# The scan's products: added one by one by GpSimd, or six at a time in trees by VectorE

### What does this kernel compute?

```python
# u, dt: (256 channels, L=256); Bm, Cm: (L, 16); A: (256, 16)
for n in range(16):                       # one state
    dA  = exp(dt * A[:, n])
    h_n = scan(h * dA + dt * u * Bm[:, n])        # along time
y = sum over n of h_n * Cm[:, n] + D * u          # the sum that the change touches
out = y * silu(z)
```

### What does the change do?

The products of six states are kept in a slice of `w2` (columns 2752 and up, which the index load `id2` fills later). After states 5, 11 and 15 VectorE adds the kept ones pairwise in a tree (six: 768, 256 and 256 columns; four: 512 and 256) and adds the result to `y3` (256 columns). GpSimd's `scan_sum` is gone. The load of `id2`, and everything behind it in SyncE's queue, waits until the last of the three sums is in `y3`.

```diff
@@ -169,7 +169,7 @@
         conv, u3, dt3, du3, dBu, hs = (tS(2, S) for _ in range(6))
         dA = [tS(2, S) for _ in range(2)]
         xpad = tS(2, S + TAPS - 1)
-        prod = [sb(f"prod{i}", [P, 2, P]) for i in range(2)]
+
         y3 = sb("y3", [P, 2, P])
         xp = sb("xp", [XPR, S])
         bcr, dtl = xp[0:3 * BC, :], xp[3 * BC:XPR, :]
@@ -183,6 +183,8 @@
         mx_am, mx_s, mx_i = (sb(n, [P, 2, QP // BLK]) for n in ("mx_am", "mx_s", "mx_i"))
         w2 = sb("w2", [P, 2 * N2 + ND2])
         mx_c = w2[:, 0:QP]
+        PSLOT = 6
+        prods = w2[:, 2 * N2:2 * N2 + PSLOT * 2 * P].rearrange("p (s n) -> p s n", s=PSLOT)
         regT = sb("regT", [P, 3 * FF * KD // 2])
         tT = carve(regT)
         wgT0, wuT0, wdT0 = tT(KD, FF, dt=BF16), tT(KD, FF, dt=BF16), tT(FC, DIM, dt=BF16)
@@ -394,6 +396,7 @@
             idx = w2[:, :].bitcast(I32)
             for lo, name in ((0, "ig2"), (N2, "iu2")):
                 sp.dma_start(idx[:, lo:lo + N2].rearrange("p (k n) -> p k n", k=KD), a[name]).then_inc(ld_idx, 16)
+            sp.wait_ge(y_done, -(-NST // PSLOT))
             id2, full = idx[:, 2 * N2:].rearrange("p (c n) -> p c n", c=C2), INTER2 // P
             sp.dma_start(id2[:, 0:full, :], a["id2"][0:full * P, :].rearrange("(c p) n -> p c n", p=P)).then_inc(ld_idx, 16)
 
@@ -472,13 +475,6 @@
                 pool.tensor_copy(bc3[2 * BC:, :], bcr[2 * BC:, :]).then_inc(bc_done, 1)
                 pool.wait_ge(bc_done, 1)
 
-            def scan_sum(n):
-                pool.wait_ge(prod_done, n + 1)
-                if n:
-                    pool.wait_ge(y_done, n)
-                else:
-                    pool.wait_ge(y_init, 1)
-                pool.tensor_tensor(y3[:, :, :], y3[:, :, :], prod[n % 2][:, :, :], ALU.add).then_inc(y_done, 1)
 
             blocks = lambda v: v.rearrange("p (n k) -> p n k", k=BLK)
 
@@ -515,10 +511,6 @@
                         mx_units(2 * SCALE_AT[i] + c)
                 if i in ROUND_AT:
                     mx_values(ROUND_AT[i])
-                for n in states_at(i):
-                    scan_sum(n)
-            for n in states_at(H0):
-                scan_sum(n)
             for t in range(NT):
                 ln_pow(LN_F0, t)
 
@@ -989,6 +981,8 @@
                 dve.tensor_tensor(du3[:, :, :], du3[:, :, :], own_time[:, :].unsqueeze(1).to_broadcast([P, 2, S]), ALU.mult).then_inc(du_done, 1)
                 dve.wait_ge(du_done, 1)
 
+            prod_seen = [0]
+
             def state(n):
 
                 dve.wait_ge(bc_mm, n + 1)
@@ -998,10 +992,24 @@
                 dve.wait_ge(dA_done, n + 1)
                 dve.tensor_tensor_scan(flat(hs), flat(dA[n % 2]), flat(dBu), 0.0, ALU.mult, ALU.add).then_inc(scan_done, 1)
                 dve.wait_ge(scan_done, n + 1)
-                if n >= 2:
-                    dve.wait_ge(y_done, n - 1)
-                dve.tensor_tensor(prod[n % 2][:, :, :], hs[:, :, P:], bank(SSM_BANK)[:, S:S + P].unsqueeze(1).to_broadcast([P, 2, P]),
-                                  ALU.mult).then_inc(prod_done, 1)
+                dve.tensor_tensor(prods[:, n % PSLOT].rearrange("p (c l) -> p c l", c=2), hs[:, :, P:],
+                                  bank(SSM_BANK)[:, S:S + P].unsqueeze(1).to_broadcast([P, 2, P]), ALU.mult).then_inc(prod_done, 1)
+                if n % PSLOT == PSLOT - 1 or n == NST - 1:
+                    sum_states(n % PSLOT + 1)
+
+            def sum_states(left):
+
+                dve.wait_ge(prod_done, prod_seen[0] + left)
+                prod_seen[0] += left
+                while left > 1:
+                    half = left // 2
+                    link(dve.tensor_tensor(prods[:, 0:half], prods[:, 0:half], prods[:, left - half:left], ALU.add))
+                    left -= half
+                if prod_seen[0] == PSLOT:
+                    dve.wait_ge(y_init, 1)
+                y = y3[:, :, :].rearrange("p c l -> p (c l)")
+                dve.tensor_tensor(y, y, prods[:, 0], ALU.add).then_inc(y_done, 1)
+                dve.wait_ge(y_done, -(-prod_seen[0] // PSLOT))
 
             def mx_scales(i):
 
@@ -1384,7 +1392,7 @@
                 ln_apply(LN_L3, t)
 
             dve.wait_ge(sx_done, 1)
-            dve.wait_ge(y_done, NST)
+            dve.wait_ge(y_done, -(-NST // PSLOT))
             dve.tensor_tensor(z3[:, :, :], y3[:, :, :], sx[:, :, :], ALU.mult).then_inc(z_done, 1)
             add_tile(0, z_tr, 1, bank(0)[:, 0:DIM], z_add)
             dve.wait_ge(z_add, 1)
```

### What did one profiled run look like?

How to read it: one execution, slowest core, us unless ns; L and a number is a source line. 1 busy time by engine, 2 the same in 40 slices (tenths; PEclk the granted TensorE clock), 3 DMA queues, 4 the chain that set the end, 5 groups by cost and what they waited for, 6 DMA issues and landing times.

```text
span 367.4 us, 3777 instructions; the slowest of 8 cores (363.5 to 367.4 us)
## 1 busy us (share of the span) xinstructions
PE 266.4 (73%) x1196; PEld 186.0 (51%) x1196; DVE 282.0 (77%) x474; ACT 144.6 (39%) x304; POOL 181.1 (49%) x174
## 2 busy tenths in 40 slices
PE   0986887598689777857367989611769995699296
PEld 0664666385557565742235578301434453276195
DVE  2439689969998999689957999679997779685302
ACT  1267764546354854862211224121434441210011
POOL 2122177644765666242716729792509874771100
PEclk9999689959968996696765999655687997579669
DMA  7998000000000000669940000000000000000000
GB/s 214 329 351 285 4 0 0 2 0 0 0 3 0 2 0 2 239 175 309 340 120 0 0 2 1 0 0 1 2 0 0 2 1 0 0 2 1 0 0 16
DMA packets 6880, 22.05 MB, mean 60 GB/s; under 512 B 1710, under 2 KB 3434, under 8 KB 5100
## 3 DMA queue, kind: packets, MB, share of 16 engines
q1 hardware_dynamic: 6444, 20.94, 17.7%
q10 hardware_dynamic: 416, 0.87, 0.8%
HBM read 21.68 MB, written 0.13 MB: 59 GB/s over the span
## 4 chain that ended last, share of the span: by engine, by line
DVE 43%; PE 31%; POOL 10%; issue 9%; ACT 4%; DMA 1%; POOLq 0%; DVEq 0%; ACTq 0%
PE PS L1670 7%; DVE regS L999 5%; POOL regS L543 4%; DVE regS L1163 3%; DVE w L1163 3%; PE PS L1678 3%; PE PS L1476 2%; PE PS L1483 2%; PE PS L1448 2%; DVE nmx L946 2%; DVE mx_am L1012 2%; PE PS L1615 2%; DVE regS L995 2%; DVE w L1023 2%; DVE regT L1324 2%
## 5 line engine op out<-in xcount | busy, mean ns | idle before, releaser
L543 POOL TENSOR_SCALAR regS<-regS,lutd,lut 128x536 f32<-128x536 int32 x56 | 60.7, 1093 | 11.1 <-DVE w L1163 10.4
L1163 DVE COPY_PREDICATED regS<-regL,regS 128x536 f32<-128x536 uint32 x32 | 30.0, 959 | 9.0 <-POOL regS L543 8.8
L999 DVE TENSOR_TENSOR_SCAN regS<-regS 128x512 f32<-128x512 f32 x16 | 29.7, 1859 | 0.6
L647 ACT ACTIVATE regL<-PS,nb,rq 128x256 f32<-128x256 f32 x32 | 17.7, 557 | 31.0 <-DVE nb L948 31.0
L1163 DVE COPY_PREDICATED w<-regL,regS 128x536 f32<-128x536 uint32 x24 | 22.0, 916 | 3.6 <-POOL regS L543 3.1
L1404 PE MATMUL PS<-first_pack,xn 128*128 128x128 f32 x22 | 7.1, 420 | 23.2 <-DVE xn L920 23.1
L481 POOL TENSOR_TENSOR y<-y,prod 128x256 f32<-128x256 f32 x16 | 18.8, 1176 | 10.2 <-DVE prod L1003 9.9
L496 POOL TENSOR_TENSOR raw<-raw,w 128x1024 f32<-128x1024 f32 x6 | 14.1, 2347 | 18.1 <-DVE raw L1026 18.1
L543 POOL TENSOR_SCALAR w<-regS,lutd,lut 128x536 f32<-128x536 int32 x8 | 8.4, 1052 | 27.0 <-DVE regS L1163 27.0
L1476 PE MATMUL PS<-regL 128*128 128x256 f32 x64 | 20.9, 458 | 0.0
L1483 PE MATMUL PS<-regW,regL 128*128 128x256 f32 x64 | 19.8, 443 | 0.0
(11 more groups left out here) (275 smaller groups left out, 746.1 us busy)
## 6 DMA issues: line engine op xcount, KB each, us to landing
regW<-in_W SPq DMA_DIRECT2D x4, 1024.0 KB, 17.1
regW<-in_W SPq DMA_DIRECT2D x4, 512.0 KB, 14.8
raw<-in_wg SPq DMA_DIRECT2D x2, 1024.0 KB, 18.2
raw<-in_wu SPq DMA_DIRECT2D x2, 1024.0 KB, 20.7
raw<-in_wd SPq DMA_DIRECT2D x2, 1024.0 KB, 20.6
regW<-in_wg SPq DMA_DIRECT2D x1, 1024.0 KB, 7.0
regW<-in_wu SPq DMA_DIRECT2D x1, 1024.0 KB, 10.4
regW<-in_wd SPq DMA_DIRECT2D x1, 1024.0 KB, 12.7
```

Source lines behind the costliest of these rows:

```text
L543: last = pool.tensor_scalar(dst, lut_b0[i % 2][:, :].bitcast(I32), lutd[:, leaf:leaf + 1], lut[:, 2 * leaf:2 * leaf + 1], ALU.mult, ALU.add)
L647: last = act.activation(p0[i % 2][:, q, :], bank(S_BANK + i % 2)[:, q * S:(q + 1) * S], ACT.Exp, bias=nb0[:, i % 2, q:q + 1], scale=rq[:, ...
L999: dve.tensor_tensor_scan(flat(hs), flat(dA[n % 2]), flat(dBu), 0.0, ALU.mult, ALU.add).then_inc(scan_done, 1)
L1163: pick_ = lambda to, m, other: dve.copy_predicated(to, m, other).then_inc(lut_pick, 1)
```

### How fast was the old version?

| what | before |
|---|---|
| time, median of 3 runs | 371.21 us (370.55 to 371.44) |
| span of the profiled execution, slowest core | 367.4 us (cores 363.5 to 367.4) |
| VectorE busy | 282.0 us, 77%, 474 instructions |
| TensorE busy | 266.4 us, 73% |
| GpSimd busy | 181.1 us, 49%, 174 instructions |
| ScalarE busy | 144.6 us, 39% |
| the 16 additions to `y3` on GpSimd (L481) | 18.8 us, mean 1176 ns |
| the 16 scans on VectorE (L999) | 29.7 us, mean 1859 ns |
| chain that ended last | VectorE 43%, TensorE 31%, GpSimd 10% |

### Did it help?

The edit cost 2.4% of the run time.

| | before | changed |
|---|---|---|
| median of 5 runs each, us | 371.21 (369.78 to 372.25) | 380.86 (376.84 to 381.89) |
| profiled execution, slowest core, us | 367.4 | 376.8 |
| middle of its 8 cores, us | 365.7 | 374.5 |
| GpSimd busy, us | 181.1 | 161.9 |
| VectorE busy, us | 282.0 | 286.6 |

The ratio is 1.0243, 95% interval 1.019 to 1.0296: the kernel became 9.0 us slower (7.1 to 11.0). GpSimd shed 19 us of busy time and the kernel lost 9. Ratios, and medians over the timed runs of the cores' spans and clocks, leave out executions in a slower state, in which one die mostly ran over 1% longer than the other at a lower granted clock.

What follows compares the result with a forecast made beforehand. VectorE was taken to bound the kernel where the change acts. Terms: 6.4 + 0.3 + 1.5 - 0.8 - 0.24, about 7.1 us, perhaps 0.7 of it hidden behind TensorE; forecast 377.6 us, range 374.6 to 380.8.

Steps and rivals of the forecast that it cites:

- the held load: Before the table differences: VectorE waits for the down indices, whose load waits for the last sum; 1.5 us added.
- 0.7 us was taken as hidden: Of the whole added time of about 7.1 us, perhaps 0.7 us is hidden behind TensorE.
- Eleven additions: On VectorE after states 5, 11 and 15: about 2.4 us per sum of six, 1.6 for the last; together 6.4.
- Products that no longer overlap the next instruction: On VectorE: products lose their overlap with the instruction that follows, adding 0.3 us.
- the held wait only changes owner: At the first sum, about 90.9 us: GpSimd already held L1023 until 92.1; the held time passes to the sum.
- GpSimd's sixteen additions: At two places where both engines want SBUF, they slow VectorE (1.09 us against 0.69); removing them saves 0.8 us in all.
- The weights that queue behind it: Layer 1 and 2 weights, queued behind the down indices' load, were expected in time; no cost was added.

### Why was the prediction right, and where its sizes were off?

The main cause is the additions' new place on VectorE, at points of its order where it has nothing to wait for. With the products in a tile of their own, so that no load is held, and the trees still on VectorE, the kernel took 380.89 us; with only the additions left out as well it took 371.08, against 371.86 for the kernel before on that chip. The direction was forecast for that reason. The size came out at the upper edge: 377.6 us was forecast, 374.6 to 380.8, and the median is 380.86, or 380.2 by the ratio. That the range reaches it is in part luck, as errors of opposite sign met in the sum: the held load was put 1.2 us too high, 0.7 us was taken as hidden and was not, and 1 to 2 us come from a wider spread between the cores, for which the sum has no term.

Point by point:

- *Eleven additions cost 6.4 us, 2.4 for a sum of six and 1.6 for the last.* Right. The second sum takes 1.87 + 0.43 us and lengthens its stretch by 2.5; the first lengthens its own by 2.0, as the 0.4 us that GpSimd's addition cost there is gone; the last is 1.6 us long.
- *Products that no longer overlap the next instruction cost 0.3 us.* Right: from the start of a product to the next start it was 0.33 us (90.48 to 90.81) and is 0.45 ahead of a tree (89.94 to 90.39), three times.
- *At the first sum VectorE was held by GpSimd already, and the held wait only changes owner.* Right: the rounding's first instruction behind it (L1023) took 1.81 us before; now the tree takes 2.95 instead of 1.87 and that instruction 0.69.
- *GpSimd's sixteen additions cost VectorE 0.8 us, at two places.* Right on VectorE, as one instruction at each place took 1.1 us before and takes 0.69 without them. In the time it can't be seen: with no additions on either engine the ratio to the kernel before is 0.9994.
- *The held load of the down indices costs 1.5 us.* Too large. VectorE's wait for the indices was 0.75 us on the slowest core and 0 to 2.0 over the eight; the stretch grew by 0.6 us, and the next one gave back 0.3. With the load held alone in the kernel before, the ratio was 0.9998. The 768 KB landed in 4.5 us, not 5.3.
- *The weights that queue behind it come in time.* Not on every core. In the changed kernel one core of eight waited 0.25 us for a weight load behind the indices; with the load held alone, two did, for 1.16 and 1.80 us.
- *About 0.7 us of the additions is hidden behind TensorE.* This step failed: nothing of the last sum was hidden. Its stretch grew by 2.0 us for a sum of 1.6. VectorE's waits for TensorE ahead of states 14 and 15 were 2.46 and 0.82 us on the changed kernel's slowest core, no shorter than the 2.32 and 0.58 before. Part of this is clock: on cores granted 0.77 to 0.78 in the stretch before and after, it grew from 9.7 to 11.7 us; the three cores granted 0.85 to 0.87 took 10.6 to 10.7. That a delay in the middle of the chain only moves such a wait, because TensorE works on from VectorE's score maxima, is read from the kernel's order and was not tested by itself. Work put directly ahead of a wait can be absorbed: with the sums cut into batches of five, four, five and two, three of them ahead of such points, the kernel took 375.53 us against 377.66 for the kernel before on the same chip (0.9959). But that was a chip with a lower clock, and on its cores with a high one the batches of five and four cost time.

What the stages don't explain: in the profiled executions the middle core grew by 8.8 us. Of it 5.8 stand from the scan of state 2 to the first addition to X behind the scan, 0.3 from there to layer 0's down product, 0.8 ahead of state 2, before any sum, and 1.5 behind the down product. The kernel with no additions at all shows 1.9 us more in that last part, at an unchanged total time (371.08 against 371.86), so that part is mostly a quick profiled execution of before rather than the change. But 0.35 us of it stand at one place on every core, between the first two additions to X behind the down product, with the load held or not, and in no kernel without the trees on VectorE in batches of six; why is open. Over the timed runs with no load held, the middle core grew by 6.8 us, near what the additions take, and the slowest by 8.8; the two lie 4.6 us apart, and 2.7 before. Without the additions they lie 2.8 apart. So the wider spread comes with the additions, and so does a clock of 0.810 instead of 0.817. How they bring it about stays open.

### What carries over to other kernels?

An engine's idle share says nothing about where its work is free. Find the waits of the bounding engine, on every core and at the clock that it is granted, and put added work directly ahead of one. Where TensorE was granted 0.70 to 0.74 of full speed, a batch of four or five products there cost next to nothing; on a core granted 1.00 the batch of four cost its 1.6 us. Behind states 5, 11 and 15 the eleven additions lengthened the scan's part by about 6 us. Fewer, larger instructions are not the better choice as such: sixteen single additions were 0.9 us more work than eleven in trees, and cost 376.3 us against 380.9, as some of them fell into waits (the stretch with the last three took 9.29 us, and 9.62 before). The Trainium skill, Perfetto Trace Analysis, section Optimizing Scalar/DVE Operations, says that grouping can raise the throughput of a saturated engine; the work did shrink here, the path did not. And small operations of a less busy engine may be left where they are even if they take 1.2 us there and 0.4 on the faster engine.

### What did the runs show of the hardware?

Exclusion between VectorE and GpSimd cost no more when VectorE had more to do: at the first sum VectorE lost about 1.1 us to GpSimd's scaling whether the instruction that met it was a bitwise AND of 1,024 columns (1.81 us for 0.68), a tree's addition (tree 2.95 for 1.87) or a single addition (1.50 for 0.42). The same tree of six (768, 256 and 256 columns) and the addition to y take 2.3 us on VectorE and 5.0 us on GpSimd. The same work between two states mostly took longer where the granted clock was lower: without a sum in it, from state 8 to 9, 6.45 us on a core granted 1.00, 7.3 at 0.76 to 0.80 and 8.6 at 0.69 to 0.72, though two cores took 8.3 at 0.82 and 0.86. The first 640 KB of the down indices took 8.8 us to land behind 1.4 MB in the same queue. Held back by 14.8 us, with nothing ahead of it, the 768 KB landed 4.5 us after their issue; VectorE's own work between needed 6.5 us, so the slowest core waited 0.75 us for the last piece of the indices.
